# Graph layer on one core: the edges of the dense sets counted by half of the source blocks, the query softmax one unit later, the weight copies and seven edge tiles a unit inside the first pass

### What does this kernel compute?

```python
neigh = segment_sum(xn[src], dst) / max(deg, 1)
gnn   = relu(concat(xn, neigh) @ W + b); gnn /= max(norm(gnn), 1e-12)
q, k, v = split(xn @ Wqkv)                     # 8 heads of 32
q = softmax(q, per head) * 32**-0.5;  k = softmax(k, over the nodes)
mix   = layernorm(((k^T v) applied to q) @ Wout) * gamma
x     = x + gnn + mix
out   = x + moe(layernorm(x))                  # 8 experts, top 2, gelu
```

### What was edited?

The order of the dense work is now by sweeps: a sweep is one half of the blocks of one set. Its 11 groups are counted one after another, and from the third on each is followed by a chunk (2 or 3 blocks) of the products of the sweep before, which has the other half. The one-hots are made for two tiles and one half at a time, so `lo_onehot` is made twice; the ring holds ten tiles (five groups) of half the columns. The planner's costs and the first pass's budget change with it, and a unit of the first pass takes 7 gathered tiles instead of 6; the main part has 49 fewer, and no other change. In the first pass `split_projection` of a block moves to the start of the next unit, `exp_q` to the middle of that unit's first dense pieces, and `turn_q` with `copy_qt` to its end. The copies of the expert weights go out one a unit, in units 2 to 17, the biases in unit 18.

```diff
-DOH_RING = 8
-DOH_BATCH = 4
-MULT_CHUNK = 7
+DOH_RING = 10
+BUILD_LEAD = 2
...
-B1_TILES, B2_TILES = 6, 8
-B1_DENSE, B2_DENSE = 3.6, 6.9
-BUILD_COST, HI_COST, FINISH_COST = 0.46, 0.23, 0.6
+B1_TILES, B2_TILES = 7, 8
+B1_DENSE, B2_DENSE = 3.2, 6.9
+BUILD_COST, HI_COST, FINISH_COST = 0.23, 0.22, 0.6
...
+def chunks_of(half):
+    his = HALF_HI[half]
+    ends = [his.start + len(his) * (n + 1) // SET_GROUPS for n in range(SET_GROUPS)]
+    return [range(a, b) for a, b in zip([his.start] + ends, ends)]
 def dense_pieces():
     pieces = []
-    for s in range(SETS):
-        for g in range(SET_GROUPS):
-            pieces.append((BUILD_COST, Build(s, g)))
-            if g == 2 and s:
-                pieces.append((FINISH_COST, Finish(s - 1)))
-        for h in range(0, BLOCKS, MULT_CHUNK):
-            pieces.append((HI_COST * MULT_CHUNK, Mult(s, range(h, h + MULT_CHUNK))))
+    for n in range(2 * SETS + 1):
+        builds = [Build(n // 2, n % 2, g) for g in range(SET_GROUPS)] if n < 2 * SETS else []
+        mults = [Mult((n - 1) // 2, (n - 1) % 2, c) for c in chunks_of((n - 1) % 2)] if n else []
+        for k in range(SET_GROUPS + BUILD_LEAD):
+            if k < len(builds):
+                pieces.append((BUILD_COST, builds[k]))
+            if k >= BUILD_LEAD and mults:
+                pieces.append((HI_COST * len(mults[k - BUILD_LEAD].chunk), mults[k - BUILD_LEAD]))
+            if k == 5 and n % 2 and n > 1:
+                pieces.append((FINISH_COST, Finish((n - 3) // 2)))
     return pieces + [(FINISH_COST, Finish(SETS - 1))]
...
-            for e in range(EXPERTS):
-                for n, w in enumerate((w1, w2)):
-                    to = pack_cols[:, e, n * KC * D:(n + 1) * KC * D].rearrange("p (k h) -> p k h", k=KC)
-                    sp.dma_start(to, w[e].rearrange("(k p) h -> p k h", p=P)).then_inc(pack_made, 16)
-            sp.dma_start(pack_cols[:, :, 2 * KC * D:PACK],
-                         b1t.rearrange("p (e k) -> p e k", k=KC)).then_inc(pack_made, 16)
+            def pack_expert(e, n, w):
+                to = pack_cols[:, e, n * KC * D:(n + 1) * KC * D].rearrange("p (k h) -> p k h", k=KC)
+                sp.dma_start(to, w[e].rearrange("(k p) h -> p k h", p=P)).then_inc(pack_made, 16)
...
+                if 2 <= b < 2 + 2 * EXPERTS:
+                    pack_expert((b - 2) // 2, b % 2, (w1, w2)[b % 2])
+                if b == 2 + 2 * EXPERTS:
+                    sp.dma_start(pack_cols[:, :, 2 * KC * D:PACK],
+                                 b1t.rearrange("p (e k) -> p e k", k=KC)).then_inc(pack_made, 16)
...
+            def build_half(p):
+                q = (p.set * 2 + p.half) * SET_GROUPS + p.group
+                pe.wait_ge(dense_onehots, q + 1)
+                wait(pe, half_evicted, q - BUILD_BUFS + 1)
+                keys = HALF_KEYS[p.half].stop - HALF_KEYS[p.half].start
+                for n in range(GROUP_TILES):
+                    place = (q * GROUP_TILES + n) % DOH_RING
+                    mm = pe.matmul(build[q % BUILD_BUFS][:, 0:keys], lo_onehot3[:, place, :],
+                                   key_onehot3[:, place, 0:keys], start=n == 0, stop=n == GROUP_TILES - 1,
+                                   skip_group_check=True)
+                mm.then_inc(half_built, 1)
+            def multiply(p):
+                s, first = p.set, p.chunk.start == HALF_HI[p.half].start
+                if first:
+                    pe.wait_ge(half_evicted, (s * 2 + p.half + 1) * SET_GROUPS)
+                if first and p.half == 0:
+                    wait(pe, set_copied, s)
...
                 dense(u.before)
                 sum_tiles(u.tiles)
-                if u.block:
-                    turn_q(u.block - 1)
                 keys_values(u.block)
                 selves_queries(u.block)
                 dense(u.after)
+                if u.block:
+                    turn_q(u.block - 1)
                 turn_zones(u.tiles)
...
-                dense(u.before)
+                dense(u.before[:len(u.before) // 2])
+                if b:
+                    exp_q(b - 1)
+                dense(u.before[len(u.before) // 2:])
                 copy_zones(u.tiles)
-                if b:
-                    copy_qt(b - 1)
                 act.wait_ge(kv_filled, b + 1)
                 wait(act, kv_stored[b % 2], b // 2 * 16)
                 wait(act, k_maxed, b)
                 act.activation(kv_b[b % 2], kv_bank[:, :], ACT.Copy).then_inc(kv_copied, 1)
                 dense(u.after)
-                exp_q(b)
+                if b:
+                    copy_qt(b - 1)
+            exp_q(BLOCKS - 1)
...
+            def make_dense_onehots(q):
+                if q >= 2 * GROUPS_IN_ALL:
                     return
-                place = t % DOH_RING
-                if t >= DOH_RING:
-                    dve.wait_ge(half_built, (t + DOH_BATCH - DOH_RING) // GROUP_TILES * 2)
-                compare(lo_onehot3[:, place:place + DOH_BATCH, :], iota16[:, :], lo_pairs3[:, t:t + DOH_BATCH, :], P)
-                compare(key_onehot3[:, place:place + DOH_BATCH, :], iota_key[:, :],
-                        rel_pairs[:, t:t + DOH_BATCH, :], KEY_COLS).then_inc(dense_onehots, 1)
-            dense_lead = DOH_RING // DOH_BATCH
+                sweep, group = divmod(q, SET_GROUPS)
+                s, half = divmod(sweep, 2)
+                t = (s * SET_GROUPS + group) * GROUP_TILES
+                place = q * GROUP_TILES % DOH_RING
+                cols = HALF_KEYS[half].stop - HALF_KEYS[half].start
+                cols += cols % 2
+                wait(dve, half_built, q - DOH_RING // GROUP_TILES + 1)
+                compare(lo_onehot3[:, place:place + GROUP_TILES, :], iota16[:, :], lo_pairs3[:, t:t + GROUP_TILES, :],
+                        P)
+                compare(key_onehot3[:, place:place + GROUP_TILES, 0:cols],
+                        iota_key[:, HALF_KEYS[half].start:HALF_KEYS[half].start + cols],
+                        rel_pairs[:, t:t + GROUP_TILES, :], cols).then_inc(dense_onehots, 1)
...
                 wait(dve, qs_stored[b % 2], b // 2 * 16)
+                if b:
+                    dve.wait_ge(turn_filled, USE["qt", b - 1] + 1)
...
+                if u.block:
+                    split_projection(u.block - 1)
                 for _ in onehots(u.tiles):
                     pass
                 dense(u.before)
                 if u.block:
+                    max_keys(u.block - 1)
                     soften_q(u.block - 1)
-                    max_keys(u.block - 1)
                 dense(u.after)
-                split_projection(u.block)
                 add_zones(u.tiles)
+            split_projection(BLOCKS - 1)
             soften_q(BLOCKS - 1)
             max_keys(BLOCKS - 1)
```

More of the change, by code:

```diff
@@ L79 @@
 LAG = 2
-assert BLOCKS == CHUNK * CHUNKS and DENSE_TILES % DOH_BATCH == 0 and DENSE_TILES % DOH_RING == 0
+assert BLOCKS == CHUNK * CHUNKS
 C_EYE = P
@@ L116 @@
 Unit = namedtuple("Unit", "kind block tiles before after")
-Build = namedtuple("Build", "set group")
-Mult = namedtuple("Mult", "set chunk")
+Build = namedtuple("Build", "set half group")
+Mult = namedtuple("Mult", "set half chunk")
 Finish = namedtuple("Finish", "set")
@@ L247, in use_order @@
     for u in B1_UNITS:
-        order += [("xn", u.block), *dense_uses(u.before)]
+        order += [("xn", u.block), *dense_uses(u.before), *dense_uses(u.after)]
         order += [("qt", u.block - 1)] if u.block else []
-        order += dense_uses(u.after) + [("zone", z) for z in zone_ends(u.tiles)]
+        order += [("zone", z) for z in zone_ends(u.tiles)]
     order += [("qt", BLOCKS - 1), "k_col", "k_row"]
```

53 lines of the change are left out of this document (16 added, 37 removed).

### What does the profiler show before the change?

One profiled execution on the slowest core, in us unless ns is written; L12 is line 12 of the kernel. 1 busy time (PEld: TensorE's weight loads), 2 busy tenths in 40 slices (PEclk: granted clock), 3 DMA queues, 4 the chain that ended last, 5 costly groups with the idle time before them and its releaser, 6 DMA issues.

```text
span 2237.5 us, 31285 instructions
## 1 busy us (share of the span) xinstructions
PE 1689.0 (75%) x10026; PEld 1265.1 (57%) x10026; DVE 969.8 (43%) x2909; ACT 616.7 (28%) x1669; POOL 1173.8 (52%) x1154
## 2 busy tenths in 40 slices
PE   2068888888888998999875676558888878776773
PEld 2045555555557777777752555446666656555552
DVE  8334444544544454444421788735243543321101
ACT  5223333333332333333310000022222222222221
POOL 1435455545654777777777765743534641413112
PEclk9999999999999999999985766678878788787877
DMA  6935455555543434444443454466767876766664
GB/s 218 209 106 163 158 158 161 176 158 170 165 139 109 124 115 121 118 121 120 115 148 108 146 158 132 150 208 220 243 208 239 259 235 202 228 199 206 209 195 148
DMA packets 226534, 378.50 MB, mean 169 GB/s; under 512 B 34107, under 2 KB 153320, under 8 KB 226376
## 3 DMA queue, kind: packets, MB, share of 16 engines
q1 hardware_dynamic: 171512, 226.61, 32.3%
q0 software_dynamic: 54864, 149.89, 23.1%
HBM read 283.72 MB, written 96.85 MB: 170 GB/s over the span
## 4 chain that ended last, share of the span: by engine, by line
PE 51%; DVE 14%; DMA 11%; SPq 6%; POOL 6%; ACT 5%; issue 5%; DVEq 0%; POOLq 0%; ACTq 0%
DMA sb_stage<-sent_tokens 9%; PE ps_zone L913 7%; PE ps_zone L915 7%; PE ps_hidden L1108 5%; POOL sb_ring L789 5%; PE ps_expert L1118 5%; PE ps_proj L977 4%; PE ps_hidden L984 4%; DVE sb_key_onehot L1519 4%; PE ps_zone L869 3%; PE ps_zone L871 3%; PE ps_expert L1122 3%; PE ps_expert L903 2%; ACT sb_adjacency L1213 2%; PE ps_hidden L1097 2%
## 5 line engine op out<-in xcount | busy, mean ns | idle before, releaser
L789 POOL DMA_INDIRECT sb_ring<-xn_table,sb_idx x947 | 970.6, 1025 | 669.4 <-PE ps_zone L871 347.4
L913 PE MATMUL ps_zone<-sb_arena,sb_adjacency 128*121 128x256 f16 x1372 | 313.5, 274 | 4.9 <-ACT sb_adjacency L1213 4.8
L915 PE MATMUL ps_zone<-sb_arena,sb_adjacency 128*121 128x257 f16 x1372 | 312.7, 274 | 0.0
L869 PE MATMUL ps_zone<-sb_ring,sb_onehot 128*128 128x256 f16 x947 | 260.3, 303 | 54.4 <-DMA sb_ring<-xn_table,sb_idx 33.9
L871 PE MATMUL ps_zone<-sb_ring,sb_onehot 128*128 128x257 f16 x947 | 261.9, 305 | 0.0
L837 POOL DMA_INDIRECT sb_stage<-answers,sb_arena x98 | 94.0, 959 | 282.7 <-DVE sb_arena L1860 167.6
L1097 PE MATMUL ps_hidden<-sb_consts,sb_stage 128*128 128x128 f32 x266 | 69.2, 351 | 186.4 <-DMA sb_stage<-sent_tokens 186.2
L1519 DVE TENSOR_TENSOR sb_lo_onehot<-sb_iota,sb_lo_pairs 128x512 f16<-128x512 f16 x154 | 65.5, 425 | 303.4 <-PE ps_expert L903 170.6
L1519 DVE TENSOR_TENSOR sb_key_onehot<-sb_iota_key,sb_rel 128x2160 f16<-128x2160 f16 x154 | 196.6, 1276 | 0.0
L913 PEld LDWEIGHTS ps_zone<-sb_arena,sb_adjacency 128*121 128x121 f16 x1372 | 185.3, 135 | 18.4 <-ACT sb_adjacency L1213 11.9
L915 PEld LDWEIGHTS ps_zone<-sb_arena,sb_adjacency 128*121 128x121 f16 x1372 | 185.7, 135 | 7.9 <-issue 7.9
(11 more groups left out here) (214 smaller groups left out, 2877.4 us busy)
## 6 DMA issues: line engine op xcount, KB each, us to landing
sb_adjacency<-expert_pack SPq DMA_DIRECT2D x54, 513.0 KB, 4.1
sb_key_onehot<-expert_pack SPq DMA_DIRECT2D x53, 513.0 KB, 4.2
sb_stage<-sent_tokens SPq DMA_DIRECT2D x133, 128.0 KB, 3.9
answers<-sb_stage SPq DMA_DIRECT2D x133, 128.0 KB
sent_tokens<-sb_zeros SPq DMA_DIRECT2D x42, 384.0 KB, 4.5
sb_ring<-xn_table,sb_idx POOLq DMA_INDIRECT x947, 3.0
sb_w_kv<-expert_pack SPq DMA_DIRECT2D x26, 513.0 KB, 4.2
keys_values<-sb_stage SPq DMA_DIRECT2D x49, 256.0 KB, 2.3
```

The lines of the kernel that those rows point to most:

```text
L789: pool.indirect_dma_start(ring3[:, place, 0:2 * D], None, table, bass.IndirectOffsetOnAxis(tile_idx, 0)).then_inc(signal, 16)
L869: pe.matmul(zone_bank[:, 0:D], oh, rows[:, 0:D], start=first, stop=False, skip_group_check=True)
L913: pe.matmul(set_sum[0:SET_ROWS, 0:D], adj3[:, h, :], rows16[:, h, 0:D], start=h == 0, stop=False, skip_group_check=True)
L915: mm = pe.matmul(set_sum[0:SET_ROWS, 0:D + 1], adj3[:, h, :], rows16[:, h, D:2 * D + 1], start=False, stop=h == BLOCKS - 1, skip_group_che ...
```

### What were the times without the change?

| | us |
|---|---|
| three runs | 2241.81, 2246.07, 2254.47 (median 2246.07) |
| profiled execution | 2239.25 |
| its span, first to last instruction | 2237.5 |
| TensorE busy in it | 1689.0 |
| GpSimd busy | 1173.8 |
| VectorE busy | 969.8 |
| ScalarE busy | 616.7 |

### Faster or slower?

The kernel now needs 4.4% less time.

The changed kernel takes 2149.16 us (median of 4 runs, 2143.55 to 2156.16) against 2249.15 in the runs of before beside it: ratio 0.956, 95% interval 0.951 to 0.961. Six runs on another chip gave 2146.14, ratio 0.958 (0.953 to 0.963). The profiled execution took 2156.16 us, 83 less than that of before.

A forecast was written before the change was run, and what follows sets the result against it. The prediction took the first pass as bound by TensorE and its waits, the second by GpSimd's gathers. Its terms, -43 - 63 - 10 - 15 = -131 us, took the median of 2246.07 to 2115, range 2050 to 2185.

The forecast's parts named there:

- Weight copies, -43: Start of the first pass: x loads no longer queue behind weight copies, first copy of keys and values 43 us earlier.
- Units, -63: First pass: 48 units fall from 11.42 to 10.1 us each through counting by halves, 63 us less.
- the seventh tile: First pass: 12 products of 6 tiles take 1.35 us, so one more tile adds 0.22 us a unit.
- the stall behind the softmax's turn: End of each first-pass unit: the turn of x waits for ScalarE's copy of the softmax's turn, +0.6 us.
- The 8.33 us unit: First pass before: a short unit without counting, 28 products, taken as the base for the new unit time.
- rival C: First pass: VectorE's queue order replaces the removed wait, units stay at 11.2 us, 10 us gained, total 2168; 20%.
- the allowance of 0.4 us: First-pass unit: 0.4 us added for evictions and one-hots that come late now and then.
- Second pass, -10: Second pass: shorter compares delay gathers less; 17 us by the sum, taken as 10 us less.
- The scaling of meetings by half the square of the length: Second pass: gathers meet compares at random, each costing half its squared length; 0.16 us a gather falls to 0.077.
- Rival D: Second pass: gathers wait out whole pairs of compares, 1.90 us each, pass 724 us, total 2303; 5%.
- None as long as 2 us: Second pass, a sign to look for: no gather takes 2 us, their average stays under 1.09 us.
- 49 gathers out of the main part, -15: Main part: without 49 gathers and their 98 products it is 15 us shorter, between 0 and 30.

The follow-up runs named there:

- the softmax back: The changed kernel with the query softmax's steps in their old places on TensorE, ScalarE and VectorE: 2172.77 us, ratio 0.970.
- copies alone: The kernel before with only the weight copies moved into units 2 to 17 of the first pass: 2202.21 us, ratio 0.981.
- the ring of 4: The changed kernel with the ring for dense one-hots cut from 10 tiles to 4: 2150.97 us, ratio 0.960.

### Why was the prediction right, by its steps?

The forecast was 2115, the result 2149, inside the range; of the 131 us of the sum 83 came in the one profiled execution and 97 in the other (2142.0 us). Two of its four parts came, in sum if not in every cause, and two did not; the range was wide enough for that.

*Weight copies, -43.* Right: -40 and -42 here, -42 alone. The first copy came at 88 to 90 us for the 87 worked out from the gathers' start, and the copies are hidden in units 2 to 17.

*Units, -63.* Measured -55.6. The terms that a run shows alone are near: the seventh tile costs 0.32 instead of 0.22, the stall behind the softmax's turn 0.63 instead of 0.6, as the row of before said. What failed is where the gain was put. The prediction took the 8.33 us unit as what counting by halves leaves, and put the softmax's move down as a price of 0.6, though it saw that the split would no longer stand ahead of the zones' adds. By the run with the softmax back, counting by halves, the smaller budget and the tile give 0.49 of the 1.10 us between "copies alone" and the changed kernel, and the move the other 0.62, its own stall paid (0.46 of it is idle time of TensorE). The mechanism is a part of rival C's, VectorE's queue order: the split holds up the softmax and the zones' adds. Its other part, evictions of the counts held up on ScalarE, cost TensorE 0.02 us a unit in that run; only its copies of zones were waited for longer. C named this as what might spoil the gain; that moving the split and the exponential into the next unit gains by taking these waits away was not seen. The 8.33 us unit also lay wholly at full clock, with TensorE never idle (last section), so that the sum held a gain of clock that it didn't name. And the allowance of 0.4 us for late evictions and one-hots was not needed (0.02 us a unit), while the unit still came out 0.17 above 10.1: so the base of 8.33 was some 0.4 us too low by this count, and that the allowance covered it is luck.

*Second pass, -10.* Failed: -7 to +5 in two profiles of one kernel, none on average; the three other runs with 8 tiles and this ring that keep the compares took 547 to 553 us, against 552 before. The scaling of meetings by half the square of the length held for lone compares: gathers under 2 us lost 40 us over 299 before and 19 over 303 after. But compares in pieces form trains, and a gather isn't let in between two of them. Rival D's mechanism, held through more than a pair, was at work in 2 to 4 of 100 gathers and took half to nearly all of the gain back. "None as long as 2 us" was wrong. Without dense compares the pass was 30 to 42 us shorter; the bound had been 42. The 0.65 us that the prediction gave a pair of compares is not the sum of its own 0.29 and 0.44; in the train above a pair follows a pair after 0.55 us, since the two overlap, so VectorE keeps up as it said.

*49 gathers out of the main part, -15.* Failed: nothing that can be seen, the lower end of its 0 to 30. The two stretches of the earlier trace rows differ in place (steps of the heads against steps without), and 0.35 us a job was put down to the gathers. Answers 28 to 57, the same jobs with and without gathers, take 178 and 176 us on average. Gathers cost there once they are late: 98 more at 1.8 a step cost 23 us, with 44.5 us of TensorE waiting for them, at 1.6 a step 6, with 10.5.

The 48 us that the first profile lacks of 131 are 3 and 7 of the first two terms, 10 + 5 of the third and 15 + 8 of the last, the 8 within its spread. Of the signs named, the waits of GpSimd (47 us) and the idle 0.6 us came as said; the last gather leaves 261 us earlier (1552.62 for 1813.39), not 100 to 150, since all 49 are taken from the end of the gathers.

### What carries over to other kernels?

When a change has two parts on one path, work out each with the other left as it was; a wait that is named as a rival may be what the other part removes. A short unit that is taken as the base of a sum brings along all that made it short, here the full clock too. An amount of work that leaves a stage is worth only what the stage waits for it: compare the same steps with and without it, not two stretches at different places. After one engine is relieved, count what the other one needs in each stage (here 1.37 us a gather in the second pass) and move work to where it is covered: one tile less was worth more than half of the whole change.

### What did the runs show of the hardware?

*A gather waits out a whole train of compares.* GpSimd's indirect gather that meets a VectorE compare with both inputs in SBUF ends 0.82 us after it, and after the last of an unbroken train: 5.68, 3.48 and 2.93 us behind trains (the last with the ring of 4). All 36 gathers of 2 us or more in the second pass of the changed kernel's two profiles and of the two with shorter rings end 0.81 or 0.82 us after the last such instruction. The Trainium skill, "SBUF — State Buffer", section "Who interferes with whom", says that a VectorE instruction with two SBUF inputs and a GpSimd one that reads SBUF exclude each other. The trace agrees, and an instruction with one input in PSUM doesn't hold the gather up: the one of 3.48 us,

```profile
838.68 3.48 POOL L802 DMA_INDIRECT sb_ring<-xn_table,sb_idx  x1 [0.30 <-issue]
...
840.91 0.43 DVE L1535 TENSOR_TENSOR sb_key_onehot<-sb_iota_key,sb_rel 128x552 f16<-128x552 f16 x1
841.27 0.15 DVE L1619 CAST sb_set_deg<-ps_turned 128x1 f16<-128x1 f32 x1
841.34 0.41 DVE L1620 TENSOR_TENSOR sb_sums<-ps_turned,sb_sums 128x256 f32<-128x256 f32 x1
```

ends at 842.16, 0.82 after the compare that ended at 841.34, though an add with one input in PSUM runs from 841.34 to 841.75. By that rule alone, without trains, the second pass should have gained: gathers under 2 us lost 19 us instead of 40.

*The clock.* In the first pass before, TensorE's granted clock fell where it counted. TensorE busy, clock, DMA share and GB/s, before and then after:

```profile
180.00:190.00 10.00, 6.08 (x35) 0.72 0.24 78
190.00:200.00 10.00, 7.64 (x35) 0.94 0.62 193
200.00:210.00 10.00, 9.02 (x44) 0.83 0.18 53
210.00:220.00 10.00, 10.00 (x70) 1.00 0.79 248
```

```profile
180.00:190.00 10.00, 8.83 (x57) 1.00 0.80 219
190.00:200.00 10.00, 8.77 (x55) 1.00 0.94 236
200.00:210.00 10.00, 8.09 (x48) 1.00 0.84 190
210.00:220.00 10.00, 9.36 (x61) 1.00 0.88 229
```

The stretches below 1.00 are, or follow, those in which it idled; evenly fed it keeps the full 2.4 GHz through all 499 us. Taken apart, the clock of before stands at 1.00 or at 0.50, which is 1.2 GHz. One of 14 low stretches in the first pass, and the 8.33 us unit that the prediction started from:

```profile
140.10:146.90 6.80, 5.74 (x13) 0.50 0.27 77
...
207.90:216.23 8.33, 8.33 (x53) 1.00 0.76 236
```

The 14 are 61 us long, with TensorE busy for 55 of them; one product of a tile or a set follows another there after 0.214 us, elsewhere after 0.112. At full clock the 55 would be some 28, which makes 0.57 us a unit, an estimate: about half of what the units gained. With the softmax back 22 us are left at the low clock, in the changed kernel none. TensorE's busy time agrees: it fell from 9.86 to 9.13 us a unit (457.78 over 530 us of 11.42, 426.95 over 480 of 10.26), though a unit has about as many products as before, two more of the tile and 2.7 fewer dense ones. No run changes the clock alone.
